# A recurrence on one core: its products from two fp32r parts per number where they were from three bf16 parts

**Trace summary.** How to read it: one execution, slowest core, us unless ns; L and a number is a source line. 1 busy time by engine, 2 the same in 40 slices (tenths; PEclk the granted TensorE clock), 3 DMA queues, 4 the chain that set the end, 5 groups by cost and what they waited for, 6 DMA issues and landing times.

```text
span 2210.4 us, 156044 instructions
## 1 busy us (share of the span) xinstructions
PE 2080.2 (94%) x63415; PEld 1981.4 (90%) x63415; DVE 1969.1 (89%) x17710; ACT 1205.2 (55%) x8449; POOL 331.3 (15%) x784
## 2 busy tenths in 40 slices
PE   9999999999999999999999999999999999999998
PEld 8898888988888888888988889888889888898888
DVE  8888888888888888888888888888888888888888
ACT  4555555555555555555555555555555555555555
POOL 3111111111111111111111111111111111111110
PEclk9999999999999999999999999999999999999999
DMA  2000000000000000000000000000000000000000
GB/s 63 17 23 14 24 23 14 23 14 23 24 14 24 20 18 24 14 24 23 14 24 14 23 24 14 23 19 19 24 14 24 23 14 23 14 23 23 14 19 14
DMA packets 20882, 45.65 MB, mean 21 GB/s; under 512 B 2752, under 2 KB 2880, under 8 KB 20160
## 3 DMA queue, kind: packets, MB, share of 16 engines
q1 hardware_dynamic: 19728, 35.66, 5.0%
q10 hardware_dynamic: 432, 0.02, 0.0%
HBM read 18.89 MB, written 16.78 MB: 16 GB/s over the span
## 4 chain that ended last, share of the span: by engine, by line
PE 54%; DVE 35%; ACT 6%; issue 4%; POOL 0%; DMA 0%; ACTq 0%; POOLq 0%
PE bank L309 45%; DVE bank L527 14%; DVE bank L517 11%; ACT bank L421 6%; PE bank L296 6%; DVE arg_s L527 5%; DVE hist L483 3%; DVE hist L489 3%; PE bank L304 2%; PE bank L321 1%; POOL leak L218 0%; DMA bias_s<-bias_dram 0%; POOL hist L229 0%; POOL xpart L237 0%; POOL zu L233 0%
## 5 line engine op out<-in xcount | busy, mean ns | idle before, releaser
L309 PE MATMUL bank<-hist,wh_whole 128*128 128x24 bf16 x16384 | 1352.0, 174 | 124.8 <-DVE hist L489 124.7
L309 PEld LDWEIGHTS bank<-hist,wh_whole 128*128 128x128 bf16 x16384 | 1249.6, 97 | 223.2 <-DVE hist L489 199.3
L309 PE MATMUL bank<-hist,wh_rest 128*128 128x24 bf16 x16384 | 1337.1, 173 | 0.0
L309 PE MATMUL bank<-hist,wh_third 128*128 128x24 bf16 x16384 | 1336.8, 173 | 0.0
L309 PEld LDWEIGHTS bank<-hist,wh_rest 128*128 128x128 bf16 x16384 | 1260.9, 97 | 0.0
L309 PEld LDWEIGHTS bank<-hist,wh_third 128*128 128x128 bf16 x16384 | 1227.4, 96 | 0.0
L421 ACT ACTIVATE bank<-bank 128x8 f32<-128x8 f32 x4096 | 652.0, 162 | 956.2 <-DVE bank L517 941.7
L517 DVE TENSOR_REDUCE bank<-bank 128x8 f32<-128x24 f32 x4096 | 726.9, 192 | 234.2 <-PE bank L309 234.2
L489 DVE TENSOR_TENSOR hist<-hist 128x8 f32<-128x8 f32 x4092 | 615.2, 161 | 0.0
L483 DVE TENSOR_TENSOR hist<-hist 128x8 f32<-128x8 f32 x4092 | 584.3, 163 | 0.0
L527 DVE TENSOR_TENSOR_SCAN bank<-bank,zu 128x16 f32<-128x16 f32 x3072 | 495.1, 191 | 0.1
(11 more groups left out here) (32 smaller groups left out, 823.9 us busy)
## 6 DMA issues: line engine op xcount, KB each, us to landing
xpart<-x_dram SPq DMA_DIRECT2D x64, 256.0 KB, 3.0
y_dram<-ybuf SPq DMA_DIRECT2D x63, 256.0 KB, 2.0
wz_whole<-wz_dram SPq DMA_DIRECT2D x4, 256.0 KB, 4.6
wh_whole<-wh_dram SPq DMA_DIRECT2D x4, 256.0 KB, 6.6
y_dram<-ybuf SPq DMA_DIRECT2D x1, 240.0 KB, 2.0
alpha_s<-alpha_dram ACTq DMA_DIRECT2D x1, 2.0 KB, 3.3
hist<-h_dram ACTq DMA_DIRECT2D x1, 16.0 KB, 3.8
bias_s<-bias_dram ACTq DMA_DIRECT2D x1, 2.0 KB, 4.3
```

What stands on the lines that cost most here:

```text
L309: return pe.matmul(part_sets(slot, j), w_block("h", w, j, k), upper(hist[:, (slot - 1) % BODY, :, cols(k)]), start=False, stop=False, skip ...
```

**Old kernel.**

| | before |
|---|---|
| median of 2 runs | 2211.32 us (2211.27 to 2211.36) |
| the profiled execution, its time | 2212.26 us |
| the profiled execution, its span | 2210.4 us |
| granted TensorE clock | 0.999 |
| PE (matmul) busy | 2080.2 us, 94%, 63415 instructions |
| PEld (weight load) busy | 1981.4 us, 90% |
| DVE (VectorE) busy | 1969.1 us, 89%, 17710 instructions |
| ACT (ScalarE) busy | 1205.2 us, 55% |
| POOL (GpSimd) busy | 331.3 us, 15% |
| chain that ended last | PE 54%, DVE 35%, ACT 6%, issue 4% |

**Task.**

```python
# x: (8, 1024, 512), h_t = cond: (8, 512), W: (512, 1024), b, alpha: (512,), all float32
Wh = W[:, :512]; Wz = W[:, 512:]
leak = 1.0 - alpha
def step(h, z_t):
    gate = sigmoid(h @ Wh.T + z_t @ Wz.T + b)
    h_new = tanh(h * leak + gate * z_t)
    return h_new, h_new
_, hs = scan(step, h_t, swapaxes(x, 0, 1))      # 1024 steps, one after the other
return x + swapaxes(hs, 0, 1)
```

**Change tried.** Weights, input and state are each split into two fp32r parts (a copy that converts to fp32r, and the difference), kept in arrays of their own beside the fp32 originals. A state pass has 16 columns, and there are 32 of them; the input product has four passes of 128 columns per step. The bias stays in three bf16 parts, and the fillers stay bf16 on the identity, now 16 columns wide.

```diff
-    PARTS = 3
+
+    PARTS = 2
+    BIAS_PARTS = 3
...
-    LEFT = [(2, 1, 2)]
+    LEFT = [(2, 1, 1)]
...
-        w_rest = {m: sb(f"w{m}_rest", [P, CH, CH * P], fp32) for m in "zh"}
-        w_third = {m: sb(f"w{m}_third", [P, CH, CH * P], bf16) for m in "zh"}
-        bias_s = sb("bias_s", [P, PARTS, CH], fp32)
+        w_part = {m: [sb(f"w{m}_{part}", [P, CH, CH * P], fp32r) for part in ("high", "low")] for m in "zh"}
+        bias_s = sb("bias_s", [P, BIAS_PARTS, CH], fp32)
...
-        xpart = sb("xpart", [P, 2, PARTS, BLK, COLS], fp32)
+        xin = sb("xin", [P, 2, BLK, COLS], fp32)
+        xpart = sb("xpart", [P, 2, PARTS, BLK, COLS], fp32r)
         zu = sb("zu", [P, BODY, COLS, 2], fp32)
-        hist = sb("hist", [P, BODY, PARTS, COLS], fp32)
+        hist = sb("hist", [P, BODY, COLS], fp32)
+        hpart = sb("hpart", [P, BODY, PARTS, COLS], fp32r)
...
         def w_block(m, w, j, k):
 
-            at = slice(k * P, (k + 1) * P)
-            return w_third[m][:, j, at] if w == PARTS - 1 else upper((w_whole, w_rest)[w][m][:, j, at])
+            return w_part[m][w][:, j, k * P:(k + 1) * P]
...
+            def split_x(whole, high, low, a, count):
+
+                if a == 1:
+                    pool.tensor_copy(high, whole).then_inc(x_high, count)
+                else:
+                    pool.tensor_tensor(low, whole, high.bitcast(fp32), ALU.subtract).then_inc(x_split, count)
...
                     mm = pe.matmul(bank[parity][j][:, 0:SET], w_block("z", w, j, k),
-                                   upper(xpart[:, parity, a, :, cols(k)]),
+                                   xpart[:, parity, a, :, cols(k)],
...
                 return pe.matmul(part_sets(slot, j), w_block("h", w, j, k),
-                                 upper(hist[:, (slot - 1) % BODY, :, cols(k)]),
+                                 hpart[:, (slot - 1) % BODY, :, cols(k)],
...
-                nc.scalar.activation(hist[:, slot, 0, cols(j)], arg_pairs(slot, j)[:, 1::2], ACT.Tanh)\
+                nc.scalar.activation(hist[:, slot, cols(j)], arg_pairs(slot, j)[:, 1::2], ACT.Tanh)\
...
-                    dve.tensor_tensor(w_rest[m][:, j], w_whole[m][:, j], upper(w_whole[m][:, j]), ALU.subtract)\
-                        .then_inc(w_rests, 1)
+                    dve.tensor_copy(w_part[m][0][:, j], w_whole[m][:, j]).then_inc(w_highs, 1)
                 else:
 
-                    dve.wait_ge(w_rests, j + 1 + CH * "zh".index(m))
-                    dve.tensor_tensor(w_third[m][:, j], w_rest[m][:, j], upper(w_rest[m][:, j]), ALU.subtract)\
+                    dve.wait_ge(w_highs, j + 1 + CH * "zh".index(m))
+                    dve.tensor_tensor(w_part[m][1][:, j], w_whole[m][:, j], w_part[m][0][:, j].bitcast(fp32), ALU.subtract)\
                         .then_inc(w_split[m], 1)
...
-            def second_part(j, slot):
-                whole = hist[:, slot, 0, cols(j)]
-                dve.tensor_tensor(hist[:, slot, 1, cols(j)], whole, upper(whole), ALU.subtract).then_inc(h_rest[j], 1)
-
-            def third_part(j, slot, count):
-
-                dve.wait_ge(h_rest[j], count)
-                rest = hist[:, slot, 1, cols(j)]
-                dve.tensor_tensor(hist[:, slot, 2, cols(j)], rest, upper(rest), ALU.subtract).then_inc(h_split[j], 1)
+                    dve.wait_ge(x0_high, 1)
+                    dve.tensor_tensor(xpart[:, 0, 1], xin[:, 0], xpart[:, 0, 0].bitcast(fp32), ALU.subtract)\
+                        .then_inc(x0_split, 1)
+
+            def high_part(j, slot):
+                dve.tensor_copy(hpart[:, slot, 0, cols(j)], hist[:, slot, cols(j)]).then_inc(h_high[j], 1)
+
+            def low_part(j, slot, count):
+
+                dve.wait_ge(h_high[j], count)
+                dve.tensor_tensor(hpart[:, slot, 1, cols(j)], hist[:, slot, cols(j)],
+                                  hpart[:, slot, 0, cols(j)].bitcast(fp32), ALU.subtract).then_inc(h_split[j], 1)
 
             def leak_times_h(slot_in, slot_out):
 
-                dve.tensor_tensor(zu[:, slot_out, :, 1], hist[:, slot_in, 0, :], leak[:], ALU.mult).then_inc(leaked, 1)
+                dve.tensor_tensor(zu[:, slot_out, :, 1], hist[:, slot_in, :], leak[:], ALU.mult).then_inc(leaked, 1)
...
                     mix(1, slot, now)
                     mix(2, slot, now)
-                    rest(0)
+                    high(0)
                     mix(3, slot, now)
-                    third(0)
-                    rest(1)
-                    rest(2)
-                    third(1)
-                    rest(3)
-                    third(2)
-                    third(3)
+                    low(0)
+                    high(1)
+                    high(2)
+                    low(1)
+                    high(3)
+                    low(2)
+                    low(3)
```

More of the change, by code:

```diff
@@ L8, in cond_resid_kernel @@
     bf16 = mybir.dt.bfloat16
+    fp32r = mybir.dt.float32r
     ALU = mybir.AluOpType
@@ L103, in cond_resid_kernel @@
         bias_split = sem("bias_split")
-        w_rests = sem("w_rests")
+        w_highs = sem("w_highs")
         w_split = {m: sem(f"w{m}_split") for m in "zh"}
@@ L107, in cond_resid_kernel @@
         aux_clear = sem("aux_clear")
-        x_rest = sem("x_rest")
+        x_high = sem("x_high")
         x_split = sem("x_split")
-        x0_rest = sem("x0_rest")
+        x0_high = sem("x0_high")
         x0_split = sem("x0_split")
@@ L120, in cond_resid_kernel @@
         h_full = [sem(f"h_full{j}") for j in chunks]
-        h0_rest = sem("h0_rest")
-        h_rest = [sem(f"h_rest{j}") for j in chunks]
+        h0_high = sem("h0_high")
+        h_high = [sem(f"h_high{j}") for j in chunks]
         h_split = [sem(f"h_split{j}") for j in chunks]
@@ L165, in load_x @@
             def load_x(t, parity):
-                sp.dma_start(xpart[:, parity, 0], x[:, x_steps(t)].rearrange("p (t c) -> p t c", c=COLS))\
+                sp.dma_start(xin[:, parity], x[:, x_steps(t)].rearrange("p (t c) -> p t c", c=COLS))\
                     .then_inc(loaded_x[parity], 16)
@@ L222, in _ @@
             pool.tensor_scalar(leak[:], leak[:], -1.0, 1.0, ALU.mult, ALU.add).then_inc(leak_link, 1)
-            pool.tensor_tensor(hist[:, BODY - 1, 1, :], hist[:, BODY - 1, 0, :], upper(hist[:, BODY - 1, 0, :]),
-                               ALU.subtract).then_inc(h0_rest, 1)
-            pool.wait_ge(h0_rest, 1)
+            pool.tensor_copy(hpart[:, BODY - 1, 0, :], hist[:, BODY - 1, :]).then_inc(h0_high, 1)
+            pool.wait_ge(h0_high, 1)
             for j in chunks:
-                rest = hist[:, BODY - 1, 1, cols(j)]
-                pool.tensor_tensor(hist[:, BODY - 1, 2, cols(j)], rest, upper(rest), ALU.subtract)\
-                    .then_inc(h_split[j], 1)
+                pool.tensor_tensor(hpart[:, BODY - 1, 1, cols(j)], hist[:, BODY - 1, cols(j)],
+                                   hpart[:, BODY - 1, 0, cols(j)].bitcast(fp32), ALU.subtract).then_inc(h_split[j], 1)
             pool.wait_ge(leak_link, 2 + CH)
[L233 to L238, removed]
+            pool.tensor_tensor(zu[:, 0, :, 1], hist[:, BODY - 1, :], leak[:], ALU.mult).then_inc(leaked, 1)
+            def split_x(whole, high, low, a, count):
[3 more added lines that the diff above has]
+                    pool.tensor_tensor(low, whole, high.bitcast(fp32), ALU.subtract).then_inc(x_split, count)
             pool.wait_ge(loaded_x[1], 16)
@@ L243, in _ @@
                     if a == 2:
-                        pool.wait_ge(x_rest, PIECE * (k + 1))
-                    split_x(lambda a: xpart[:, 1, a, :, cols(k)], a, PIECE)
+                        pool.wait_ge(x_high, PIECE * (k + 1))
+                    split_x(xin[:, 1, :, cols(k)], xpart[:, 1, 0, :, cols(k)], xpart[:, 1, 1, :, cols(k)], a, PIECE)
             def add_y(parity, first, end):
                 at = slice(parity * BLK + first, parity * BLK + end)
-                pool.tensor_tensor(ybuf[:, parity, first:end, :], zu[:, at, :, 0], hist[:, at, 0, :],
+                pool.tensor_tensor(ybuf[:, parity, first:end, :], zu[:, at, :, 0], hist[:, at, :],
                                    ALU.add).then_inc(summed_y, end - first)
@@ L275, in emit @@
                         if a == 2:
-                            pool.wait_ge(x_rest, now - s + BLK + PIECE * (piece + 1))
+                            pool.wait_ge(x_high, now - s + BLK + PIECE * (piece + 1))
                         steps = slice(piece * PIECE, (piece + 1) * PIECE)
-                        split_x(lambda a: xpart[:, parity, a, steps, :], a, PIECE)
+                        split_x(xin[:, parity, steps, :], xpart[:, parity, 0, steps, :], xpart[:, parity, 1, steps, :],
+                                a, PIECE)
                     if r == PIECE - 1:
@@ L301, in add_bias @@
             def add_bias(parity, j):
-                for a in range(PARTS):
+                for a in range(BIAS_PARTS):
```

(26 more changed lines are left out.)

**Effect.** Slower: a run takes 269.2% more time than it did.

| | before | after |
|---|---|---|
| median of 2 runs | 2211.32 us | 8164.17 us (8162.96 to 8165.38) |
| ratio to before | 1 | 3.692 (95% interval 3.676 to 3.708) |
| span of the profiled execution | 2210.4 us | 8161.1 us |
| granted TensorE clock | 0.999 | 0.501 |
| PE busy | 2080.2 us, 94% | 8152.9 us, 100% |

The account below looks back on a forecast made before the run. The prediction took the closed loop as the bound, with the fp32r pass cost deciding: 2.06 us to the last state pass, plus 0.02 and 0.67 us, is 2.75 us a step, times 1024 is 2820 us, range 2400 to 3550.

Parts of the forecast that it names:

- The direction and the mechanism: Whole kernel: slower, chance 0.77, since the cost of one fp32r pass decides although state passes fall from 48 to 32.
- The price of a pass: Narrow fp32r state pass on TensorE: 0.057 us if the load hides the 16 columns, 0.064 us if not; 0.061 taken.
- The clock: TensorE: the prediction gave no term for it and built on durations from the kernel before.
- The sum over the loop: One step: 31 x 0.061 + 0.17 = 2.06 us of state passes, then 0.02 and 0.67 us, 2.75 us in all.
- that exception: Step's end: four wide passes and fillers fit into 0.67 us unless they cost four times a bf16 one.
- The small terms: Vector work: a copy replacing a subtraction and sums over 16 elements, not 24, save some hundredths.
- The way to faster: fp32r weights load as quickly as bf16, 0.026 us a pass; VectorE's splits set the pace, 2080 us; faster had chance 0.17.
- a pass made of several: fp32r pass on TensorE: if made internally of several passes, the kernel would take 3500 us or more.

**Why the prediction was wrong.**

**Main cause.** Two factors multiply: an fp32r pass takes 0.111 us at the full clock where a bf16 pass takes 0.026 us, and the granted clock then drops from 1.0 to 0.5, which makes it 0.213 us. With the 32 state passes widened by zero columns to 128, so that the clock stayed at 1.0, the changed kernel took 4668 us (one execution, on a chip where the kernel before took 2213 us). So of the 5953 us that the change cost, about 4668 - 2211 = 2457 us come with the dear passes and 8164 - 4668 = 3496 us with the lost clock. With its two parts stored as bf16, which leaves out what two such parts do not hold of a number, the same kernel took 2178 us, at a clock of 0.503.

**The direction and the mechanism** (slower, because fewer passes cost more in sum than they save) were right. With the same 32 passes, the type of the parts alone moved the time from 2178 to 8164 us.

**The price of a pass** was the first step that failed. It was put at 0.061 us by taking the load of four-byte weights for as long as a stream of 128 columns, 0.057 us. Measured at full clock it is 0.111 us, 1.8 times as much. At half clock 0.2134 us x 1.2 GHz are 256 cycles, two for each of the 128 weight columns (at full clock 0.111 us x 2.4 GHz are 266), and the record of a load grew from 97 ns to 192 ns at full clock and 333 ns at half. It is not the columns of the state: passes of 16 and 128 columns both took 0.213 us at half clock, and 128 and 192 columns gave 4668 and 4695 us at full clock. The longer load records point to the weights; but every pass here has a load of its own, so a fixed cost of the fp32r pass itself is not ruled out, nor can any run tell whether the weights go in twice or at half the pace. The Trainium skill, in "TensorE: Matmul & The Clock Gate", section "Weight-path perf modes — Fast Weight Load (FWL) and DoubleRow", says that fast weight load brings nothing for FP32; the trace agrees as far as fp32r weights load far slower than bf16 ones.

**The clock** was the second, and the larger: the prediction took every duration at the clock of before and never asked whether it would last. The trace of the kernel before had a sign of it: its clock fell to 0.50 at 18.9 us and was back at 1.00 from 22.3 us. In the kernel after, the granted clock was 1.00 while TensorE did fp32r passes of 128 columns up to 14.3 us, fell in the input passes right behind the first step's 32 passes of 16 columns, was 0.50 from 18.5 us, and did not come back. It is not a want of work: TensorE was occupied 100% of the span and waited 2.9 us for the state. It is not fp32r as such: two bf16 parts with 16 columns sat at 0.503 (after a start in which TensorE had waited 1.27 us and more), and passes of 128 fp32r columns ran at 1.0. What the runs show to matter is the columns in the state passes (16 or 128, at the same 0.111 us a pass and the same times up to 18.0 us), together with what came before: 128-column passes behind a stop of 10.6 us found the clock down and stayed at 0.5, at 8206 us. That kernel also kept the state in 32 slots where the one at full clock has two, and the two ran once each, on different chips; TensorE's passes are the same. The Trainium skill, in "TensorE: Matmul & The Clock Gate", table "Why this matters for your kernels", advises against gaps in which TensorE idles to avoid drops; the run with the 10.6 us stop agrees. By that advice alone the changed kernel, which hardly ever stops, would keep its clock; its trace has 0.501 all the same, and the measurement decides.

**The sum over the loop**, state passes one after the other and then 0.02 + 0.67 us of vector work, has the right form for the full clock. With 0.111 us in it, 31 x 0.111 + 0.26 + 0.02 + 0.67 gives 4.39 us a step and 4500 us; the kernel with 128 columns took 4668 us, with its 32 passes in 3.80 us of a step of 4.54 us. At half clock the form itself changes: the prediction had the wide passes and fillers fit into the 0.67 us unless they cost four times a bf16 one, and that exception came true. A wide fp32r pass took 0.95 / 4 = 0.24 us against 0.057 us; with the fillers they took 0.95 + 0.12 = 1.07 us, covered the vector work, and left a chain of TensorE alone.

**The small terms.** The prediction had some hundredths of a us saved by a copy in place of a subtraction and by shorter sums. The copy saved nothing (166 ns against 163 ns), sums over 16 elements instead of 24 saved 9 ns each (183 against 192 ns), and VectorE was no longer in the chain.

**The way to faster** was named as a pass of 0.026 us, with 2080 us. The bf16 two-part kernel had such passes and reached 2178 us, 1.5% under before: TensorE then waits for VectorE's splits (297 us in all, against 124.7 before), as the prediction had it, but the vector work gave back less. Its clock was at a half, so what it would take at the full one is open. The prediction's remark that a pass made of several would give 3500 us or more began just inside the stated range, 2400 to 3550 us, and reached past it; it was closer than the forecast, but it had no part for the clock, which cost the most.

**What to carry to other kernels.**

Price a matmul of another type from its weight load as well as its columns, and do not expect a narrow moving side to make it cheap: an fp32r pass cost nearly the same with 16, 128 and 192 columns, and 32 passes in place of 48 can't pay for passes over four times as dear (0.111 against 0.026 us). Ask of every change that thins out TensorE's columns whether the granted clock survives, even if the engine is never idle; look at the clock over the first steps of the trace, not only its mean: the kernel before has a mean of 0.999 and yet a stretch at a half, from 18.9 to 22.3 us. Where columns do not set the pace, they are nearly free: zero columns took this kernel from 8164 to 4668 us by holding the clock, but only from a start without a long stop, and the bf16 passes remain the better way (2211 us with three parts, 2178 us with two, which hold less of a number).

**What was unexpected of the hardware.**

- An engine 100% occupied can sit at half clock for the whole run: PE busy 8152.9 of 8161.1 us at a granted clock of 0.501.
- The level can depend on what came before. fp32r passes of 128 columns held 1.0 for 4666 us when they met it there, and stayed at 0.501 for 8204 us when TensorE had idled for 10.6 us ahead of them. Not every loop is like that: the kernel before fell to a half in its first steps, at 18.9 us, and was back at the full clock from 22.3 us.
- A narrow bf16 pass takes nearly the same at either clock: in the kernel before, 48 passes of 24 columns took 1.22 us at 2.4 GHz and 1.28 us at 1.2 GHz, 0.025 and 0.027 us each; with 16 columns at 1.2 GHz it is 0.026 us. The Trainium skill, "TensorE: Matmul & The Clock Gate", section "Wait — 56ns, not 53.3ns?", states a floor of about 25 ns between starts for small matmuls; the traces agree, and show that it hardly moves at the lower clock. So the low clock cost such passes about 5%, while wide bf16 passes go from 0.057 us to about 0.11 us (two of them between 1001.61 and 1001.83 us in the bf16 two-part kernel).
